# A one-core vision tower: queries' transfers issued by ScalarE, all masked keys by ScalarE, maxima by one product, parts of the schedule shifted

### Which function is being tuned?

```python
q, k = rope(q), rope(k)                       # per window and head, 64 tokens x 8
attn = softmax(q * hd**-0.5 @ k.T)            # needs the maximum of each row
h    = (attn @ v) @ proj_w.T + proj_b
xz   = rms(ln(h)) @ in_proj_w.T;  x_b, z = split(xz)
x_b  = silu(conv(x_b) + conv_b);  delta = softplus(x_b @ projDelta_w.T + b)
h_t  = exp(delta_t * A) * h_{t-1} + x_b * delta * B_t   # scan, 128 channels x 16 states
y_t  = C_t . h_t;  y = (y + D * x_b) * silu(z)
# then LayerNorm, router, two of six experts (three layers each), residual sums
```

### What was edited?

- The 4 `q_diag` transfers of a chunk are issued from ScalarE's queue in step 6 of the attention, instead of SyncE's.
- All 8 masked heads of `k_heads` are made by ScalarE (steps 5 to 8), and the 8 transfers of 16 KB per chunk are gone.
- `top_row` now holds four masked copies of the maxima, and one 512-column product brings them into a bank, in place of four 128-column ones; the score products are added to it.
- The attention begins one slot earlier in the round (keys and queries in slot 9 instead of 10); scores, maxima and what follows keep their slots of the round.
- The preparation stands one slot later, the silu and delta two slots later, softplus up to three later.
- The third bank for step 10 (`EARLY`) and the waits that belonged to it are gone; the zero products of `FILLERS` are 32 instead of 29 per round.

```diff
-AT = {"S": [9, 11, 13, 15], "max": [9 + _w for _w in range(NW)], ...
+AT = {"S": [10, 12, 14, 16], "max": [10 + _w for _w in range(NW)], ...
-FILLERS = {10: 1, 11: 3, 13: 2, 14: 4, 16: 2, 17: 1, 23: 6, 24: 2, 25: 3, 26: 3, 29: 2}
+FILLERS = {10: 2, 12: 2, 13: 3, 14: 3, 15: 1, 16: 2, 17: 2, 22: 3, 23: 5, 24: 2, 25: 3, 26: 3, 29: 1}
-SOFT = (12, 15, 16, 17, 18, 19, 20, 21)
+SOFT = (15, 16, 17, 18, 19, 20, 21, 22)
-EARLY = 10
...
-            return (c + 3, n - 9) if n >= 9 else (c + 2, n + 23)
+            return (c + 3, n - 8) if n >= 8 else (c + 2, n + 24)
...
-                        if 13 <= n < 15:
-                            heads(c + 3, 4 * (n - 13), 4 * (n - 12))
-                        if n == 15:
-                            queries(c + 3)
...
                 if names[0] == "k":
-                    if has(k - 3):
-                        pe.wait_ge(scanned.sem, scanned.at(k - 3, EARLY + 1))
                     pe.wait_ge(A["xT"].drained, A["xT"].empty(k))
...
+                pe.matmul(use.bank[:, :], top_sel[:, 2 * w:2 * w + 2, :], top_row[:, :, :], start=True, stop=True)
                 for hp in range(4):
-                    at = slice(128 * hp, 128 * hp + 128)
-                    pe.matmul(use.bank[:, at], k_heads[:, w, 2 * hp:2 * hp + 2, :], q_diag[:, w, :], start=True, stop=True)
-                    row = HEADS * w + 2 * hp
-                    last = pe.matmul(use.bank[:, at], top_sel[:, row:row + 2, :], top_row[:, :],
+                    last = pe.matmul(use.bank[:, 128 * hp:128 * hp + 128], k_heads[:, w, 2 * hp:2 * hp + 2, :], q_diag[:, w, :],
                                      start=False, stop=True, skip_group_check=True)
...
-                if n == EARLY:
-                    if has(k + 2):
-                        act.wait_ge(A["P6"].drained, A["P6"].empty(k + 2))
-                elif n == EARLY + 2:
-                    act.wait_ge(scanned.sem, scanned.at(k, n - 3))
-                elif n > 1 or past(k - 1):
+                if n > 1 or past(k - 1):
                     act.wait_ge(scanned.sem, scanned.at(k, n - 1))
...
-                    copy(top_row[0:64, :], use.bank[0:64, 0:128]).then_inc(use.drained, 1)
+                    for hp in range(4):
+                        last = act.activation(top_row[0:64, hp, :], use.bank[0:64, 0:128], ACT.Copy, scale=top_mask[0:64, hp:hp + 1])
+                    last.then_inc(use.drained, 1)
...
-                if n == 7:
+                if n == 9:
                     tables("silu_and_others")
...
+            def queries(k):
+
+                act.wait_ge(roped.sem, roped.at(k, 2))
+                for half in range(2):
+
+                    p, other = slice(64 * half, 64 * half + 64), slice(64 - 64 * half, 128 - 64 * half)
+                    src = rot[other, 0, :].rearrange("p (w i) -> p w i", w=NW)
+                    for odd in range(2):
+                        to = 64 * (half ^ odd)
+                        act.dma_start(q_diag[p, odd::2, to:to + 64], src[:, odd::2, :]).then_inc(heads_in.sem, 16)
...
-                if s in (5, 6):
+                if 5 <= s < 9:
                     for h in (2 * s - 10, 2 * s - 9):
...
                         heads(k, s)
+                        if s == 6:
+                            queries(k)
```

More of the change, by code:

```diff
@@ L80 @@
 SLOTS = 2 * NU
-AT = {"S": [9, 11, 13, 15], "max": [9 + _w for _w in range(NW)],
-      "T": [18, 19, 21, 22, 24, 25, 27, 28], "P": [20, 20, 23, 23, 26, 26, 29, 29]}
-FILLERS = {10: 1, 11: 3, 13: 2, 14: 4, 16: 2, 17: 1, 23: 6, 24: 2, 25: 3, 26: 3, 29: 2}
-SOFT = (12, 15, 16, 17, 18, 19, 20, 21)
-EARLY = 10
+AT = {"S": [10, 12, 14, 16], "max": [10 + _w for _w in range(NW)],
+      "T": [19, 20, 22, 23, 25, 26, 28, 29], "P": [21, 21, 24, 24, 27, 27, 30, 30]}
+FILLERS = {10: 2, 12: 2, 13: 3, 14: 3, 15: 1, 16: 2, 17: 2, 22: 3, 23: 5, 24: 2, 25: 3, 26: 3, 29: 1}
+SOFT = (15, 16, 17, 18, 19, 20, 21, 22)
 class Signal:
@@ L174, in tower @@
         neg_max = sb("neg_max", [128, NW, HEADS])
-        top_row = sb("top_row", [128, 128], BF16)
-        top_sel = sb("top_sel", [128, NW * HEADS, 64], BF16)
+        top_row = sb("top_row", [128, 4, 128], BF16)
+        top_sel = sb("top_sel", [128, NW * 2, 64], BF16)
+        top_mask = sb("top_mask", [128, 4])
+        top_few = sb("top_few", [128, NW * 2])
         zeros = sb("zeros", [128, 128], BF16)
@@ L241, in tower @@
         top_ready = sig("top_ready", 1)
-        heads_in = sig("heads_in", 12 * 16)
-        heads_act = sig("heads_act", HEADS // 2)
+        heads_in = sig("heads_in", 4 * 16)
+        heads_act = sig("heads_act", HEADS)
         rec_ready = sig("rec_ready", 1)
@@ L279, in past @@
             return k >= 0
-        def decay_bank(n):
-            return psum[5] if n == EARLY else decay_ps[n % 2]
         def group(n):
@@ L335, in spread_xdel @@
                 sp.dma_start(xd[:, n % 8, :], rows_of(xdel_dram, k, group(n), n // NU)).then_inc(xd_in[n % 8].sem, 16)
[L337 to L358, removed]
             def keep(k, which):
@@ L385, in body @@
                             load(c + 3)
-                        if 13 <= n < 15:
-                            heads(c + 3, 4 * (n - 13), 4 * (n - 12))
-                        if n == 15:
-                            queries(c + 3)
                     if has(c + 1):
-                        if n == 20:
+                        if n == 21:
                             keep(c + 1, 0)
-                        if n == 22:
+                        if n == 23:
                             keep(c + 1, 1)
@@ L488, in attend_first @@
                     scores(k, 2 * AT["S"].index(s))
-                if s == 17:
+                if s == 18:
                     use = A["top"]
@@ L545, in scores @@
                 if w == 0:
-                    pe.wait_ge(heads_in.sem, heads_in.at(k, 192))
-                    pe.wait_ge(heads_act.sem, heads_act.at(k, HEADS // 2))
+                    pe.wait_ge(heads_in.sem, heads_in.at(k, 64))
+                    pe.wait_ge(heads_act.sem, heads_act.at(k, HEADS))
                 for odd, use in enumerate(uses):
@@ L583, in prepare @@
             def prepare(k, q, n):
-                for s, i2 in ((2, 0), (3, 1)):
+                for s, i2 in ((3, 0), (4, 1)):
                     if n == s:
@@ L593, in prepare @@
                     at = BAND * h
-                    if n == 4 + h:
+                    if n == 5 + h:
                         use = Bk[f"conv{h}"]
@@ L600, in prepare @@
                           .then_inc(use.filled, 1)
-                    if n == 6:
+                    if n == 7:
                         use = Bk[f"z{h}"]
@@ L609, in prepare @@
                           .then_inc(use.filled, 1)
-                    if n == 9 + h:
+                    if n == 11 + h:
                         pe.wait_ge(silu_ready.sem, silu_ready.at(k, 1))
@@ L778, in _ @@
             pe.wait_ge(placed, 192)
-            pe.wait_ge(setup_dve, 11)
+            pe.wait_ge(setup_dve, 13)
             pe.wait_ge(setup_pool, 15)
@@ L794, in decay @@
                 act.wait_ge(dl_in[n % 4].sem, dl_in[n % 4].at(k, 16 * (n // 4) + 16))
-                if n == EARLY:
-                    if has(k + 2):
-                        act.wait_ge(A["P6"].drained, A["P6"].empty(k + 2))
-                elif n == EARLY + 2:
-                    act.wait_ge(scanned.sem, scanned.at(k, n - 3))
-                elif n > 1 or past(k - 1):
+                if n > 1 or past(k - 1):
                     act.wait_ge(scanned.sem, scanned.at(k, n - 1))
-                act.activation(decay_bank(n)[:, :], dl[:, n % 4, :], ACT.Exp, scale=a_neg[:, g:g + 1])\
+                act.activation(decay_ps[n % 2][:, :], dl[:, n % 4, :], ACT.Exp, scale=a_neg[:, g:g + 1])\
                    .then_inc(decayed.sem, 1)
             def values_out(k, s):
-                if s == 17:
+                if s == 18:
                     use = A["top"]
                     act.wait_ge(use.filled, use.full(k))
-                    copy(top_row[0:64, :], use.bank[0:64, 0:128]).then_inc(use.drained, 1)
+                    for hp in range(4):
+                        last = act.activation(top_row[0:64, hp, :], use.bank[0:64, 0:128], ACT.Copy, scale=top_mask[0:64, hp:hp + 1])
+                    last.then_inc(use.drained, 1)
                 for w in range(NW):
@@ L894, in prepare @@
                            .then_inc(use.drained, 1)
-                    if n == 6 + h:
+                    if n == 7 + h:
                         use = Bk[f"z{h}"]
@@ L913, in prepare @@
                         act.activation(ex_d[:, at], use.bank[:, :], ACT.Abs, bias=col("delta_b")).then_inc(use.drained, 1)
-                if n == 11:
+                if n == 13:
                     act.wait_ge(Bk["d1"].drained, Bk["d1"].empty(k))
@@ L1007, in body @@
                     far = ahead(c, n, 2)
-                    if far and far[1] != EARLY:
+                    if far:
                         decay(*far)
```

(33 more changed lines are left out.)

### Where does the old version spend its time?

One profiled execution on the slowest core, in us unless ns is written; L12 is line 12 of the kernel. 1 busy time (PEld: TensorE's weight loads), 2 busy tenths in 40 slices (PEclk: granted clock), 3 DMA queues, 4 the chain that ended last, 5 costly groups with the idle time before them and its releaser, 6 DMA issues. The chain is left out here.

```text
span 1717.1 us, 27116 instructions
## 1 busy us (share of the span) xinstructions
PE 1282.1 (75%) x8676; PEld 599.7 (35%) x8676; DVE 1252.2 (73%) x1451; ACT 993.6 (58%) x1861; POOL 1090.7 (64%) x1475
## 2 busy tenths in 40 slices
PE   2765867797877868797878878697978878775665
PEld 1442514253442525252433425252533424231221
DVE  1112578786978787887979777887968787989851
ACT  2224646657574756657575757667575757574422
POOL 2013577766767686766767676767767676977640
PEclk9966879888998989998998989998998989878775
DMA  2003679675858777776858677776758586878830
GB/s 71 3 15 81 159 194 228 178 204 155 246 160 227 198 205 193 194 204 162 238 155 227 180 209 203 204 199 176 224 154 234 159 227 197 244 214 254 223 74 6
DMA packets 215204, 303.82 MB, mean 177 GB/s; under 512 B 79436, under 2 KB 79640, under 8 KB 214936
## 3 DMA queue, kind: packets, MB, share of 16 engines
q1 hardware_dynamic: 215064, 302.10, 64.8%
HBM read 274.75 MB, written 20.97 MB: 172 GB/s over the span
## 5 line engine op out<-in xcount | busy, mean ns | idle before, releaser
L1282 POOL TENSOR_TENSOR hc<-hs,c_rep 128x512 f32<-128x512 f32 x512 | 651.3, 1274 | 334.2 <-DVE hs L1062 333.7
L1062 DVE TENSOR_TENSOR_SCAN hs<-bank,state,xd 128x512 f32<-128x512 f32 x512 | 643.6, 1271 | 67.5 <-issue 59.4
L802 ACT ACTIVATE bank<-dl,a_neg 128x512 f32<-128x512 f32 x512 | 351.8, 688 | 270.4 <-DVE hs L1062 261.9
L1052 DVE TENSOR_TENSOR xd<-xd,bank 128x1024 f32<-128x1024 f32 x256 | 306.5, 1197 | 48.3 <-DMA xd<-xdel_rows 41.5
L563 PE MATMUL bank<-q_diag,k_heads 128*128 128x128 f32 x1024 | 187.3, 308 | 5.0 <-ACT top_row L790 3.2
L563 PEld LDWEIGHTS bank<-q_diag,k_heads 128*128 128x128 f32 x1024 | 163.1, 197 | 57.9 <-issue 44.6
L456 PE MATMUL bank<-hc,wts 128*32 128x512 f32 x1024 | 162.8, 693 | 8.0 <-POOL hc L1282 4.2
L551 PE MATMUL bank<-k_heads,q_diag 64*64 64x512 f32 x512 | 89.7, 775 | 97.7 <-DMA q_diag<-rot 54.9
L621 PE MATMUL bank<-xz,wts 128*128 128x512 f32 x128 | 96.2, 843 | 79.3 <-ACT xz L902 70.0
L1082 DVE TENSOR_REDUCE neg_max<-bank 128x8 f32<-128x512 f32 x128 | 86.0, 677 | 83.5 <-PE bank L551 83.3
L446 PE MATMUL bank<-top_sel,zeros 128*128 128x512 bf16 x464 | 144.4, 417 | 0.0
(11 more groups left out here) (167 smaller groups left out, 2141.2 us busy)
## 6 DMA issues: line engine op xcount, KB each, us to landing
xd<-xdel_rows SPq DMA_DIRECT2D x512, 256.0 KB, 4.5
dl<-delta_rows SPq DMA_DIRECT2D x512, 256.0 KB, 4.2
delta_rows<-delta SPq DMA_DIRECT2D x16, 512.0 KB, 5.3
xdel_rows<-xdel SPq DMA_DIRECT2D x16, 512.0 KB, 3.4
xin<-in_x_dram SPq DMA_DIRECT2D x32, 128.0 KB, 2.6
q_diag<-rot SPq DMA_DIRECT2D x64, 64.0 KB
out_dram<-res SPq DMA_DIRECT2D x256, 16.0 KB
k_heads<-rot SPq DMA_DIRECT2D x128, 16.0 KB
```

Source lines behind the costliest of these rows:

```text
L802: act.activation(decay_bank(n)[:, :], dl[:, n % 4, :], ACT.Exp, scale=a_neg[:, g:g + 1])\
L1052: dve.tensor_tensor(pair, pair, b_ps[:, :].unsqueeze(1).to_broadcast([128, 2, BAND]), ALU.mult)\
L1062: dve.tensor_tensor_scan(hs[:, n % 4, :], decay_bank(n)[:, :], xd[:, n % 8, :], state[:, g:g + 1], ALU.mult, ALU.add).then_inc(scanned.sem, 1)
L1282: pool.tensor_tensor(hc[:, n % 8, :], hs[:, n % 4, :], c_rep[:, BAND * h:BAND * h + BAND], ALU.mult)\
```

### How fast was the old version?

| | before |
|---|---|
| time, median of 3 runs (lowest to highest) | 1718.97 us (1713.84 to 1726.07) |
| profiled execution: own time, span | 1718.97 us, 1717.1 us |
| mean granted TensorE clock | 0.878 |
| busy: PE, DVE, ACT, POOL | 1282.1, 1252.2, 993.6, 1090.7 us (75, 73, 58, 64% of the span) |
| DMA: mean rate, share of the 16 engines (the one large queue) | 177 GB/s, 64.8% |
| packets under 512 B | 79436 of 215204 |

### Did it help?

Run time went down by 3.1%.

The changed kernel takes 1667.31 us (median of 4 runs, 1661.52 to 1675.1) against 1721.49 us before (4 runs beside it): ratio 0.9693, 95% interval 0.9633 to 0.9752, so about 54 us or 3.1% less. The profiled executions span 1673.3 us after and 1717.1 us before.

A forecast was written before the change was run, and what follows sets the result against it. The prediction took VectorE to bound the rounds. It summed 35 (rotations' wait) + 40 (maxima's wait) + 5 (later silu) - 43 (ScalarE's added work) = 37 us less, 1719 - 37 = 1682 us, range 1638 to 1730.

The forecast's parts named there:

- Maxima's wait down by 40 us: VectorE's 83.5 us wait for scores before the maxima: earlier query transfers, not behind SyncE's key transfers, save about 40 us.
- Rotation's wait down by 35 us: VectorE's 48.6 us wait before the rotations: keys and queries one slot earlier, free of step 10's scan, save about 35 us.
- ScalarE's added work (64 masked keys and 64 issues) charged with 43 us: On ScalarE, slots 13 to 16: masked keys 46 us, issues 40 us; half charged, about 43 us lost.
- The later silu and the lost third bank: Silu (1.91 us and table loads) moved under the rotations' work should offset the lost bank; perhaps 5 us saved.
- The product: TensorE's selecting product falls from 114 us to perhaps half, but is mostly off the path; nothing booked in the sum.

### Why the time fell, and where the prediction held and missed

The forecast was 1682 us, 37 us less; measured were 1667 us, 54 us less, inside the range and in the direction given. That the net came so near owes something to luck: the gain booked at 40 us on one wait did not come there, one on a wait that was left out did, and a loss had about the size of the one booked but another cause. Below, scans of a round are counted from 0, step n runs from scan n to the next, and figures per round are means of rounds 3 to 13.

**The main cause.** The keys and queries now reach the scores earlier. Before, TensorE waited 16 times, 54.9 us in all, for the query transfers that SyncE issued behind eight key transfers: 8.5 to 10.5 us at each of the first four chunks, 0.3 to 2.2 us at each later one. After, it waits for no query at all, and 29.0 us, at the first four chunks alone, for ScalarE's keys. Two parts of the change each bring this about, and each suffices: with only the new way of keys and queries (ScalarE's masks and queue) the kernel took 1664.2 us, and with the old transfers in the new slots, one slot earlier, with the later preparation and the one product, 1649.3 us, against 1721.4 before. Together they gave 1667.3: in the steady rounds the second cure had nothing left to cure. The gain is thus overdetermined; neither half can be called the cause alone. That it is the arrival, more than SyncE's load, shows where SyncE went on issuing all twelve transfers as dead weight: 45 of the 57 us of the new way stayed (1679.6 us, in a kernel that has the one product too).

The profiles show where this counts. Up to the first scan 13.9 us are gained; there the first maxima of the first three chunks wait 13.7 us less for scores. In a steady round the stretch from scan 17 to 19, where VectorE needs the scores, fell from 12.4 to 10.5 us, to 10.7 with the new way alone and to 9.2 with the old transfers in the new slots; VectorE's wait for the scan's own load `xd`, 2.4 us per round before, went there too. The shifted schedule adds little on top: scans 0 to 14 gain 5.3 us per round and 14 to 17 lose 5.6. The stretch from scan 26 to 28 took 6.1 us before at a mean granted clock of 0.81, 4.7 at 1.00 with the new way alone, but 6.3 at 0.82 in the changed kernel; how clock and arrival share the gain of the new way alone was not separated.

**Maxima's wait down by 40 us: this step missed.** VectorE's wait for the scores before it takes their maxima was read as a sum (83.5 us) with one cause, and it stayed at 82.6. In the warm-up it fell, at the first maxima of the three chunks from 13.4, 13.2 and 13.7 us to 10.2, 9.2 and 7.2. In the steady rounds it rose from 1.3 to 2.7 us per round in step 18, because VectorE had stood there 2.4 us for its own load `xd` just before, and that wait vanished: the sum of the two fell only from 3.7 to 2.7 us. The forecast had left out the `xd` wait, 41.5 us before and 6.2 after.

**Rotation's wait down by 35 us: half.** It fell from 48.6 to 30.2 us. The wait of the projection's sum `hid` just behind it (18.4 us) went with it, so the two together fell by 36.8 us, about what was booked on the one.

**ScalarE's added work (64 masked keys and 64 issues) charged with 43 us: near in size by luck, wrong in cause.** The 64 issues of 0.64 us cost no time that shows: with the queries back on SyncE the time was 1666.5 us. Nor did the added keys in themselves: with the new way alone, which has them too, the stretch from scan 14 to 17 took 6.2 us as before. ScalarE and its queue in the kernel after show how the issues fit in:

```profile
946.62 1.06 ACT L880 ACTIVATE ln_d<-ex_d 128x1024 f32<-128x1024 f32 x1
946.83 1.26 ACTq L949 DMA_DIRECT2D q_diag<-rot  x2
947.58 0.67 ACT L762 ACTIVATE bank<-dl,a_neg 128x512 f32<-128x512 f32 x1
948.12 0.64 ACTq L949 DMA_DIRECT2D q_diag<-rot  x1
948.28 0.81 ACT L755 ACTIVATE v_diag<-bank 64x256 f32<-64x256 f32 x2
948.79 0.64 ACTq L949 DMA_DIRECT2D q_diag<-rot  x1
949.11 1.33 ACT L971 ACTIVATE k_heads<-rot,wts 128x512 f32<-128x512 f32 x2
```

The issues run beside the activations, and ahead of five that stand before them in the program. By the Trainium skill, "Advanced Engine Details and Errata", section "Engine Queue Depths", ScalarE's queue holds 8 instructions on this chip; five issued ahead agrees with that.

The loss came from a term that the forecast left out: of the preparation's later slots it booked only the silu's, as 5 us saved, and not softplus'. Softplus' exponential now falls behind ScalarE's first masked keys and keeps VectorE waiting 3.25 us per round. With it and its logarithm one slot earlier, a change of one line, the kernel took 1630.7 us, 37 us less; 2.1 of the 4.4 us per round lie where the wait stood, from scan 14 to 17, and 1.6 us from scan 26 to 28, at a granted clock of 0.99 instead of 0.82. With only four masked keys on ScalarE (the old transfers in the new slots) the wait was just as long (54.7 against 51.5 us), so the added keys are not what makes it.

**The later silu and the lost third bank: near what was booked (5 us saved).** The wait before scan 11, 1.6 us per round with the third bank, went; one of 1.0 us came a scan later. Both scans start 0.09 us after their decay ends, so ScalarE's late decay is what they wait for, as the forecast read it.

**The product: off the path, as said.** With four products put back the kernel took 1660.8 us, no difference that shows; the first scan started 5 us later, and step 7 of a round was 1.1 us shorter.

**SyncE's own queue: the smaller share.** The twelve issues held SyncE for 8.6 us of an unbroken row of 11.2 us, at 0.62 to 0.69 us each, where queries issued by ScalarE land 2.2 us after their issue. Put back as dead weight, they brought the `xd` wait back (37.3 us) and left 45 of the 57 us that the new way alone saves (1679.6 us against 1664.2). By the Trainium skill, "DMA: Bandwidth & Descriptors", section "Issuing engines are not separate DMA queues", a second issuing engine saves only the time of initiating a DMA, which is usually small beside the transfer; in this trace it is not small (8.6 us per chunk), but on the path it was worth some 12 of 57 us, which agrees in the outcome.

**TensorE's clock takes some back.** In the kernel after, six of the rounds 3 to 13 took 91.4 to 92.1 us, four 96.2 or 96.3 us and one 94.8 us, at unlike mean granted clocks. Two of them (span, busy time of PE, PEld, DVE, ACT and POOL, granted clock, DMA share, GB/s):

```profile
623.71:715.11 91.40, 72.30 (x516) 33.22 (x522) 77.52 (x90) 64.53 (x123) 67.59 (x92) 0.94 0.77 205
715.11:811.36 96.25, 78.20 (x516) 35.42 (x522) 77.54 (x91) 64.29 (x123) 67.70 (x92) 0.88 0.71 195
```

The instructions are the same, and TensorE is busy 5.9 us longer. In the second round its clock was for a part at the lower of its two levels (1.2 instead of 2.4 GHz) in the stalled stretch from scan 14 to 17, mean 0.79 against 1.00 in the first round, and again where the experts' weights are spread, mean 0.58 between 794.36 and 803.08 us: there scans 26 to 28 take 8.7 us, 5.9 in the first round at 0.86, and 4.7 where the clock is 1.00. The kernel before had such rounds too: in five of the eleven this stretch took 7.5 us at 0.60 to 0.62. With the new way of keys and queries alone every steady round had 0.94 and about 92.2 us, and with softplus moved nine of eleven had 0.96 and 88.7 to 89.1 us. That the stall from scan 14 to 17 brings the clock down is a reading of this order, not tested by itself.

### What carries over to other kernels?

When two parts of a change cure the same wait, time each part alone: here they gave 57 and 72 us, both together 54, and a cost of the shifted slots (softplus' late exponential on ScalarE, worth 37 us) was hidden in the sum. A wait that stands right before another in an engine's program must be added to it before anything is booked: what one gives up the next may take. And moving a stage later to cover one stall asks for a look at what its engine already does in the new slot.

### What did the hardware show that was not expected?

Transfers issued from ScalarE's queue, 0.64 us each, ran beside its activations and cost the kernel no time that shows (1667.3 us with them, 1666.5 us without, each within 0.5 to 0.6%). A steady round of one and the same program took 91.4 or 96.2 us, going with a mean granted clock of 0.94 or 0.88.
